# Dense pieces of h0 from block 1, halves of h W1 from block 11, a degree bank and own products in another order

## The diff under test

The first half of the transposes of x comes after block 0. The pieces of h0 follow blocks 1 to 10, 13 and 16 (before: 3 to 14); the halves of h W1 follow blocks 11, 12, 14, 15 and 17 to 22 (before: 15 to 24), in banks named by hand, and wait for the h0 pieces that each needs. ScalarE scales W1 ahead of the layer norm's rows, and VectorE folds it after two rounds of one-hots instead of three; VectorE takes the reciprocal for the layer norm after one round. In layer 1 VectorE reads degree bank 0 before the power of two. In layer 2 the first own product stands ahead of the size product.

```diff
--- before.py
+++ after.py
@@ -342,14 +342,15 @@
         X_LATE = 4
         Z_FREE = 4
         CONSTS = 14
-        PIECES = {0: all_of("bias", 1) + all_of("fct", K), 1: [("xT", t) for t in range(T // 2)],
+        PIECES = {0: all_of("bias", 1) + all_of("fct", K) + [("xT", t) for t in range(T // 2)],
                   2: [("xT", t) for t in range(T // 2, T)]}
-        for i in range(K * B):
-            PIECES.setdefault(3 + i, []).append(("h0", i))
+        for i, n in enumerate((1, 2, 3, 4, 5, 6, 7, 8, 9, 10, 13, 16)):
+            PIECES.setdefault(n, []).append(("h0", i))
         EARLY = 5
-        for t in range(EARLY):
-            PIECES.setdefault(NB - 2 * (EARLY - t), []).append(("y1 begun", t))
-            PIECES.setdefault(NB - 2 * (EARLY - t) + 1, []).append(("y1", t))
+        EARLY_BANKS = (3, 4, 5, 6, 7)
+        for t, (begun, done) in enumerate(((11, 12), (14, 15), (17, 18), (19, 20), (21, 22))):
+            PIECES.setdefault(begun, []).append(("y1 begun", t))
+            PIECES.setdefault(done, []).append(("y1", t))
         PIECES = [PIECES.get(n, []) for n in range(NB)]
 
         place = {}
@@ -366,7 +367,9 @@
         for n in range(NB):
             put(("adj", n), n % 3)
             for product in PIECES[n]:
-                if product[0] != "y1 begun":
+                if product[0] == "y1":
+                    put(product, EARLY_BANKS[product[1]])
+                elif product[0] != "y1 begun":
                     put(product, next(later))
         TAIL = ([("y1", EARLY), ("most", 0), ("norm", 0)] + [("y1", t) for t in range(EARLY + 1, T)]
                 + [("deg", 0), ("size", 0), ("deg", 1), ("deg", 2)])
@@ -664,6 +667,11 @@
 
                 if ks[0] == 0:
                     wait_bank(pe, stage, t)
+                if ks[0] == 0 and stage == "y1":
+                    n = ((t + 1) * R - 1) // BANK
+                    if t == 0 or n > (t * R - 1) // BANK:
+                        for i in range(n * K, (n + 1) * K):
+                            wait_emptied(pe, "h0", i)
                 for k in ks:
                     mm = nc.tensor.matmul(bank(stage, t)[0:R, :], cols[:, k, t * R:(t + 1) * R], w[:, k, :],
                                           start=(k == 0), stop=(k == K - 1))
@@ -751,7 +759,6 @@
                     elif stage == "y1 begun":
                         if i == 0:
                             pe.wait_ge(folded11, K)
-                            wait_first(pe, "h0", K * B)
                         through("y1", i, h0T, w11, range(K // 2))
                     else:
                         through("y1", i, h0T, w11, range(K // 2, K))
@@ -851,8 +858,9 @@
                 for t in range(T):
                     pe.wait_ge(res1_ready, (K - 1) * B + ((t + 1) * R - 1) // BANK + 1)
                     through("y2", t, colA, w12)
+                own_rows(0)
                 row_sizes(1)
-                for t in range(AHEAD):
+                for t in range(1, AHEAD):
                     own_rows(t)
                 for t in range(T):
                     gather_rows(parts, t, counted_)
@@ -1038,6 +1046,7 @@
                 act.wait_ge(landed, 16)
                 nc.scalar.activation(w, w, ACT.Copy, scale=c).then_inc(done, 1)
 
+            BETA = [math.log(LAMBDA / layer + 1.0) for layer in (1, 2)]
             act.wait_ge(consts, 5)
             nc.scalar.activation(warm[:, :], ones_f[0:1, 0:1], ACT.Sqrt)
             for n in range(T // 2):
@@ -1057,13 +1066,12 @@
             act.wait_ge(consts, CONSTS)
             nc.scalar.activation(rstd[0:R, :], sums[0:R, 1, :], ACT.Sqrt, bias=eps[0:R, :], scale=1.0 / D)\
                 .then_inc(std_ready, 1)
+            scaled(w11, (1.0 - ALPHA) * BETA[0], w11_in, scaled11)
             act.wait_ge(scale_ready, 2)
             for t in range(T):
                 nc.scalar.activation(rows[:, t, :], xr[:, t, :], ACT.Identity, bias=minus_mean[0:R, t:t + 1],
                                      scale=rstd[0:R, t:t + 1]).then_inc(ln_rows, 1)
 
-            BETA = [math.log(LAMBDA / layer + 1.0) for layer in (1, 2)]
-            scaled(w11, (1.0 - ALPHA) * BETA[0], w11_in, scaled11)
             for n in range(NB):
                 wait_filled(act, "adj", n)
                 got = bank("adj", n)[0:R, 0:KEY].rearrange("p (t d) -> p t d", t=T)
@@ -1345,16 +1353,14 @@
             dve.wait_ge(spans_ready, 3)
             last_round = dve.value_load(rounds[0:1, 0:1], min_val=NB // RING + 1, max_val=VISITS // RING)
             one_hot(0, 1)
-            one_hot(1, 2, range(2))
             dve.wait_ge(std_ready, 1)
             nc.vector.reciprocal(rstd[0:R, :], rstd[0:R, :]).then_inc(scale_ready, 1)
             dve.wait_ge(scale_ready, 1)
             nc.vector.tensor_tensor(minus_mean[0:R, :], minus_mean[0:R, :], rstd[0:R, :], ALU.mult)\
                 .then_inc(scale_ready, 1)
-            one_hot(1, 2, range(2, RING))
-            one_hot(2, 3)
+            one_hot(1, 2)
             diagonal(w11, (1.0 - ALPHA) * (1.0 - BETA[0]), scaled11, folded11)
-            one_hot(3, last_round)
+            one_hot(2, last_round)
 
             wait_filled(dve, "h0", K * B - 1)
             for n, (a, w) in enumerate(DEGS):
@@ -1382,12 +1388,17 @@
             dve.wait_ge(root_c_ready, 1)
             nc.vector.reciprocal(norm_c[0:R, :], norm_c[0:R, :]).then_inc(norm_c_ready, 1)
             dve.wait_ge(norm_c_ready, 1)
+            def degrees(n):
+                a, w = DEGS[n]
+                wait_filled(dve, "deg", n)
+                empty(nc.vector.tensor_scalar(root_b[:, a:a + w], bank("deg", n)[:, 0:w], 1.0, None, ALU.max), "deg", n)
+
             whole_rows("y1", 0)
+            degrees(0)
             power_of_two(0)
             second_parts(0, range(T // 2))
-            for n, (a, w) in enumerate(DEGS):
-                wait_filled(dve, "deg", n)
-                empty(nc.vector.tensor_scalar(root_b[:, a:a + w], bank("deg", n)[:, 0:w], 1.0, None, ALU.max), "deg", n)
+            for n in range(1, len(DEGS)):
+                degrees(n)
             second_parts(0, range(T // 2, T))
             dve.wait_ge(root_ready, len(DEGS))
             dve.wait_ge(scale_known, 1)
```

## The computation

```python
h = feat @ fc_w.T + fc_b                    # 1250 x 512; h0 = h
deg = segment_sum(ones_like(dst), dst)      # 20000 edges
norm = clip(deg, 1.0, None) ** -0.5
def layer(h, h0, w1, w2, b, beta):
    agg = segment_sum((h * norm)[src], dst) * norm
    f, f0 = agg * 0.9, h0 * 0.1
    return relu((1 - beta) * f + beta * (f @ w1) + (1 - beta) * f0 + beta * (f0 @ w2) + b)
res = layer(h, h, w1_1, w2_1, b_1, log(2.0))
out = layer(res, h, w1_2, w2_2, b_2, log(1.5))
```

## Where the time went without the edit

| what | before |
|---|---|
| median of the runs | 850.68 us |
| the profiled execution, its own time | 850.5 us |
| its span | 848.6 us |
| TensorE busy | 809.4 us (95%) |
| VectorE busy | 563.2 us (66%) |
| ScalarE busy | 456.9 us (54%) |
| one-hots, lines 1340 and 1341, 208 each | 71.7 and 51.7 us |
| visits' products, line 726, 208 | 56.1 us, idle before them 12.2 us |
| pieces of h0, line 690, 96 records | 36.5 us |
| y1 and y2, line 668, 160 records | 71.6 us |

### One profiled run, no edit

The page is one execution under the profiler, slowest core; times in us unless marked ns, Lnnn a source line. Parts: engine busy times, 40 slices in busy tenths (PEclk is TensorE's granted clock), DMA queues, the critical chain, the costliest instruction groups (busy, mean ns, idle before and its releaser), DMA issues.

```text
span 848.6 us, 13349 instructions
## 1 busy us (share of the span) xinstructions
PE 809.4 (95%) x4144; PEld 470.4 (55%) x4144; DVE 563.2 (66%) x1060; ACT 456.9 (54%) x941; POOL 247.4 (29%) x410
## 2 busy tenths in 40 slices
PE   4789999999999999999999999999999998999995
PEld 1344534455544444445546576666677775666674
DVE  6976776691022645513333199999986778999995
ACT  7733533501122211136655289999983435888893
POOL 3422310000000000002212166666652323666552
PEclk9999999999999999999999999999999999999998
DMA  9100001000000611101120088000000000000003
GB/s 284 45 1 1 0 1 63 2 0 1 1 0 0 189 58 37 37 25 51 37 62 26 0 361 245 2 1 2 1 1 2 1 1 1 1 1 1 1 2 123
DMA packets 18588, 35.36 MB, mean 42 GB/s; under 512 B 1282, under 2 KB 9662, under 8 KB 18145
## 3 DMA queue, kind: packets, MB, share of 16 engines
q1 hardware_dynamic: 18526, 34.55, 12.5%
HBM read 19.18 MB, written 15.36 MB: 41 GB/s over the span
## 4 chain that ended last, share of the span: by engine, by line
PE 86%; DVE 9%; issue 2%; ACT 1%; POOLq 0%; DMA 0%; POOL 0%; DVEq 0%; SPq 0%
PE ps L966 27%; PE ps L881 16%; PE ps L668 8%; PE ps L912 6%; PE ps L823 5%; PE ps L690 4%; PE ps L832 4%; PE ps L726 4%; PE ps L808 3%; PE ps L799 3%; PE ps L898 2%; DVE arena L1341 1%; PE ps L926 1%; DVE arena L1340 1%; PE ps L962 1%
## 5 line engine op out<-in xcount | busy, mean ns | idle before, releaser
L620 POOL TENSOR_TENSOR arena<-arena 128x313 f32<-128x313 f32 (+1 forms) x144 | 109.2, 758 | 494.4 <-ACT arena L1192 408.3
L966 PE MATMUL ps<-arena 128*128 128x313 f16 (+1 forms) x1792 | 248.2, 296 | 2.6 <-ACT ps L1211 1.8
L966 PEld LDWEIGHTS ps<-arena 128*128 128x128 f16 x1792 | 166.7, 97 | 83.9 <-ACT ps L1211 18.5
L1190 ACT ACTIVATE arena<-arena 128x939 f32<-128x939 f32 (+1 forms) x144 | 141.8, 985 | 84.0 <-DVE arena L1513 41.3
L1540 DVE TENSOR_TENSOR_SCAN arena<-arena 128x313 f32<-128x313 f32 (+1 forms) x144 | 149.9, 1041 | 7.2 <-POOL arena L620 7.1
L1526 DVE SCALAR_TENSOR_TENSOR arena<-ps,arena 128x936 f32<-128x936 f32 (+3 forms) x116 | 133.8, 1153 | 11.7 <-PE ps L898 7.8
L881 PE MATMUL ps<-arena 128*128 128x512 f32 (+1 forms) x384 | 134.6, 512 | 0.0
L881 PEld LDWEIGHTS ps<-arena 128*128 128x128 f32 x384 | 72.3, 189 | 61.3 <-issue 61.1
L1340 DVE TENSOR_SCALAR arena<-arena 125x500 bf16<-125x500 int16 x208 | 71.7, 345 | 25.3 <-PE ps L726 21.8
L668 PE MATMUL ps<-arena 128*125 128x512 f32 x160 | 71.6, 598 | 0.6 <-issue 0.6
L1215 ACT ACTIVATE arena<-arena 128x313 f32<-128x313 f32 (+1 forms) x144 | 66.2, 460 | 8.6 <-DVE arena L1540 4.4
(11 more groups left out here) (188 smaller groups left out, 869.1 us busy)
## 6 DMA issues: line engine op xcount, KB each, us to landing
zx_kept<-arena SPq DMA_DIRECT2D x1, 10000.0 KB, 27.1
arena<-in_L_gnn_w SPq DMA_DIRECT2D x4, 1024.0 KB, 11.8
arena<-in_x SPq DMA_DIRECT2D x5, 448.0 KB
x_kept<-arena SPq DMA_DIRECT2D x10, 224.0 KB
arena<-x_kept SPq DMA_DIRECT2D x1, 2240.0 KB
out<-arena SPq DMA_DIRECT2D x5, 448.0 KB
arena<-in_L_ffn_W_f SPq DMA_DIRECT2D x8, 256.0 KB, 2.8
arena<-in_L_ffn_W_i SPq DMA_DIRECT2D x8, 256.0 KB, 3.0
```

Of the source, the lines that this page charges most:

```text
L620: nc.gpsimd.tensor_tensor(g[:, 1, :], g[:, 1, :], g[:, 3, :], ALU.mult).then_inc(ig_ready, 1)
L966: mm = nc.tensor.matmul(ps[:, 4 * (n % 2) + q, 0:w], w_part[part][:, k, q, j * P:(j + 1) * P], oper[sw.source][:, k, a:a + w], start=(part ...
L1190: nc.scalar.activation(g[:, 0:3, :], z[:, 0:3, :], ACT.Sigmoid).then_inc(unit_gated, 1)
```

## Forecast, written ahead of the run

TensorE was taken to set the end wherever it is busy, with VectorE's one-hots feeding it before 55 us. The terms summed as 850.7 - 4.7 + 1.3 + 0.3 + 0.3 - 0.7 = 847.2 us, range 845.2 to 849.6.

## On the chip

The edit hardly moved the run time (+0.43%).

The changed kernel takes 854.19 us (median of six runs, 853.79 to 854.81) against 850.76 us before (six runs). The ratio is 1.0043, with a 95% interval of 1.0032 to 1.0053: by the ratio 3.7 us slower (the two medians differ by 3.4), where 3.5 us faster was forecast. The profiled execution took 854.0 us, with a span of 852.3 us.

The account below looks back on a forecast made before the run.

Parts of the forecast that it names:

- The early pieces gain 4.7 us: Blocks 1 to 3: with dense pieces moved there VectorE fills the ring, and 19 visits end about 4.7 us ahead.
- four of the 19 visits of blocks 1 to 3 come at the slow rate: Blocks 1 to 3: only four visits still come about every 0.92 us; after a piece, five take 2.27 us.
- that TensorE sets the end wherever it is busy: Around the change: TensorE sets the end where busy, hardly pausing from 55 us until the last h W1 tile.
- Bare blocks, 23 and 24 without their halves of h W1, cost 1.3 us: Blocks 23 and 24: without the halves, whose time let the sequencer run ahead, they cost 1.3 us in all.
- its own sign, a gap ahead of the third visit of a block: Late blocks before the change: already the third visit of a block shows a gap of 0.31 us.
- The transpose of the largest degree waits 0.3 us: After the last block: degree sums end 3.6 us later, only one 3.4 us tile stands ahead of the transpose: 0.3 us.
- VectorE's wait for rstd costs 0.3 us: At the start: VectorE reaches the reciprocal of rstd two visits sooner and waits for it, costing 0.3 us.
- Layer 1: 0: From 157 to 191 us, set by VectorE: moving a degree bank changes order, not amount, so 0.
- The own product gains 0.7 us: Layer 2: one own product covers the 0.96 us wait; second parts end near 285.2 us against 285.9: 0.7 us gained.
- The forecast's own way to slower: Blocks 1 and 2: late ScalarE copies stall TensorE by 3 us, bare blocks cost double: 852.0 us; slower given 0.05.

## Review

### Why the prediction was wrong

**The main cause.** The change moved TensorE's dense work out of a stretch whose pace is not set by TensorE's work, and put a wait of VectorE on the path that sets the time. From block 12 or so on, TensorE's loop goes at the pace at which visits are issued, 0.92 us apiece for 0.43 us of products. In the kernel before, with 18 us of dense work taken out of blocks 15 to 24, the last block ended at 134.99 us instead of 135.05. So the early pieces gained nothing that lasted, and the wait for rstd, the layer norm's scale, was added. With that wait alone taken back, the changed kernel was 0.17% slower than before instead of 0.43% (2.2 us, of which its trace shows 1.4 us, 1.0 of them at the last block); put alone into the kernel before, the wait cost 1.3 us. In the profile of the changed kernel the loss adds up so: 1.7 us at the end of block 24 (1.0 by the wait, 0.7 left of the early pieces and the blocks without dense work together), 0.7 us ahead of the transpose of the largest degree, 1.7 us of TensorE's clock, less 0.5 us gained in layer 2.

**The early pieces gain 4.7 us: wrong in size, and wrong in that it lasts.** The forecast let four of the 19 visits of blocks 1 to 3 come at the slow rate. Eight did: all seven of block 1, although transposes of x stood ahead of them, and one of block 2. A reading of this that no run isolates: those transposes wait for banks that ScalarE copied out until 34.6 us, so that the issue could not get ahead during them. The supply of one-hots is another: with the wait for rstd back in its old place the same seven visits came as slowly, and that profile names one-hots as what ended the pauses. At the start of block 4 the kernel was 1.4 us ahead at equal work, of the 4.4 us that the forecast has for that point (4.7 less 0.3 for rstd), and 2.3 us ahead with the wait for rstd back in its old place.

The step that failed most is a premise: that TensorE sets the end wherever it is busy, and hardly pauses from 55 us on, so that a lead is kept to the end of the loop. TensorE was busy for 19.68 of the 20 us from 120 to 140 us before, and still its work did not set the pace. The lead was whole at the end of block 11, and gone at the end of block 14: 1.5 us went where blocks had short pieces, halves or nothing behind them. At the start of block 23 it was 0.0 us. With long pieces at hand the loop is bound by TensorE; once they are used up it is bound by issue, and dense work done sooner only leaves pauses. Moving the dense work about inside the loop did not bring the lead back: the changed kernel with the halves of h W1 put back after blocks 15 to 24 ended its last block at 138.44 us against 138.56, with one half of 1.8 us still to come, and took 854.5 us.

**Bare blocks, 23 and 24 without their halves of h W1, cost 1.3 us: about right.** From the start of block 23 to the end of block 24 the kernel lost 1.7 us at equal work. But the forecast took this for a price of blocks 23 and 24 alone, when its own sign, a gap ahead of the third visit of a block, stood in several of the late blocks of the kernel before (0.17 to 0.34 us in four of them) and hinted that they were paced by issue.

**The transpose of the largest degree waits 0.3 us: the mechanism was right**, the size 0.7 us at equal work: VectorE's last degree sums ended 3.9 us after the block, not 3.6. With the two halves of the fifth tile of h W1 done once more after blocks 23 and 24 the wait was gone.

**VectorE's wait for rstd costs 0.3 us: too small by a factor of four or five.** The forecast saw the wait and gave no working for its price. VectorE needs 0.84 us for the one-hots of a visit, and two visits fewer ahead of the wait are 1.7 us; it had none in hand: its pause grew by 1.64 us, from 0.25 to 1.89, TensorE stood for 2.08 us, and block 0 ended 1.6 us later. With the wait alone in the kernel before, 1.4 us of that was left at the last block.

**Layer 1: 0, right.** From the end of the y1 tiles to the y2 tiles both kernels keep the same distance of 4.1 us. **The own product gains 0.7 us: the mechanism was right**, the size 0.5 us by the traces; the second parts ended near 289.0 us and held up the first gather by 0.5 us.

**The forecast's own way to slower did not come.** It had the pieces of h0 stall TensorE by 3 us in blocks 1 and 2, because ScalarE would copy too late. The piece behind block 1 began after a pause of 0.38 us, and the one behind block 2 after none. (By its terms, 847.2 + 3 + 1.3, that way comes to 851.5 us, not to 852.0.)

**The clock was not in the forecast.** In the profiled run the last four tiles took 15.5 us instead of 13.8, at a granted clock of 0.57 and 0.58 between 146 and 150 us. An execution of the same program up to that point, with the same pauses, took 13.8 us. So 1.7 us of the profile's difference may come or not come. Of eight profiles two show this drop, and neither removing the bare blocks nor keeping them decided it. The first drop, to 0.5 near 24 us, came in all five profiles with the early wait and cost little: block 0 ended 1.6 us late, no more than VectorE's longer pause. The Trainium skill (TensorE: Matmul & The Clock Gate, "What's actually happening") says that the monitor behind the clock is free-running and takes no notice of when a kernel starts. The two executions that differ after the same pauses agree with it.

Whether the change as a whole makes the later drop likelier stays open. The six runs of the changed kernel have mean granted clocks of 0.992 to 0.994, while the seven of the version with the own products of layer 2 back behind the size product have 0.988 to 0.996; too few profiles show where.

### What to carry to other kernels

A busy engine is not always the one whose work sets the pace. Before dense work is moved within a loop with dynamic bounds, measure the pace of the loop without it: if the bare loop takes as long, work inside is free, work outside is not, and an earlier place gains nothing. A pause of a producer that feeds a ring can last almost whole to the end (1.64 us left 1.4 us at the last block of the kernel before) when each stage behind it is paced by issue or by that producer; count how many slots are really in hand at that moment. Two profiles of one stretch can differ by a microsecond or two through the clock alone, so compare the same tiles at equal granted clock before a difference is put down to an edit.

### What the runs showed of the hardware

A loop visit of two 500-column bf16 products, with its register arithmetic, two waits and branch, is issued every 0.92 us on TensorE and executes in 0.43 us when the issue is ahead; a block adds about 0.7 us (3.4 us for three visits, 2.5 us for two, both with nothing dense behind the block ahead). The Trainium skill (Advanced Engine Details and Errata, "Control Flow Timing") gives 108 ns for a compare-and-branch. By that figure the branch would be, as an estimate, about a fifth of the 0.49 us between the two rates; no run here splits them.

A piece of 3.5 us let the issue get six visits ahead (2.82 us for six), one of 1.8 us two to three, 2.2 us of transposes two in the kernel before and none in the changed one.

At the lower clock, the issue-paced part of the loop ran hardly slower: a bare block of three visits took 3.4 to 3.7 us at a granted clock of 0.5 and 3.4 us at 1.0. Ten bare blocks, eight of them at 0.5, ended when ten blocks with dense halves at full clock had ended.
